# Loading the front weights at once, subtracting them on VectorE, and row sums on ScalarE in the time-mix stage

## The chip, the core and the metric

The kernel runs on one core of one Trainium2 chip. The metric is the device time of one launch in microseconds (us), taken as the median of several runs. Below, PE is TensorE, DVE is VectorE, ACT is ScalarE, POOL is GpSimd and SP is SyncE.

## The reference

Two layers work on x, 2048 rows (8 sequences of 256) of 512 numbers. Only the first half of the first layer is touched by the change:

```python
x = x + wkv(time_decay, time_first, k=_layernorm(x), v=ctx)     # a scan over the 256 steps
y = _layernorm(x)
shared = (y @ sw1.T) * square(relu(y @ swg.T)) @ sw2.T
latent, probas = y @ Wdown.T, sigmoid(y @ Wg.T)                 # top 8 of 16 experts
x = x + shared + (sum over experts of w_e * expert_e(latent)) @ Wup.T
```

with `_layernorm(x) = (x - mean) / sqrt(var + 1e-5)` over the 512 numbers of a row. An attention with its own feed-forward of 16 experts follows; both are the same in the two kernels.

## The kernel before, in words

`mix_stage` computes the scan, the second norm, the logits, the latent and the shared part. Barriers stand before and after it, and each engine runs one instruction stream whose order is written out by hand; semaphores tie the streams together. The 2048 rows are four groups g = 0 to 3 of 4 tiles of 128 rows. For one group the work goes as follows.

- First norm: DVE takes mean and variance of each row (`statistics(g, 0)`, lines 435 and 438), POOL makes the reciprocal root and the offset from them in four tiny instructions (`rstds`, lines 274 to 282), ACT writes the normed rows (`normed_rows(g, 0)`, line 333), PE turns them, and ACT takes exp of them (`keys`, line 318).
- Scan: DVE multiplies by the context (448), scans the denominator (453) and the numerator (458), adds the present step to each (466, 476), and after a reciprocal made by ACT through Ln and Exp (`guesses`, 324 and 326) forms the quotient in six instructions (`quotient`, 487 to 490). PE turns the result (626) and DVE adds it to x (`add`, 496).
- Second norm: DVE statistics (`statistics(g, 1)`), POOL, ACT (`normed_rows(g, 1)`), PE, then a split of each number into a high and a low part (ACT 340, DVE 503), because every product is made of three matmuls: high by high, low by high, high by low.
- Products: the logits (12 matmuls), whose result ACT copies (`logit`, 345) for PE to turn (645), then the latent (12) and the hidden layer of the shared part (48). ACT makes relu and square (`squares`, 357 and 359), DVE the product and its split (`hidden`, 541 to 545), PE the rows (24), DVE the last addition (551).

The stages of neighbouring groups are laid over each other: the products of group g - 1 run on PE while DVE and ACT are at the scan of group g.

The weights of this stage need the split too. Six parts (four of 656 columns of `w_front`, two of 512 of `sw2_t`) pass through a buffer of two places, `w_raw`. ACT issues the loads (those of parts 0 and 1 between 1.9 and 2.8 us), copies the high part (`weight_hi`, 381), POOL subtracts it from the raw numbers (`split_weights`, 287), and only then may the place be loaded again. All this stands in ACT's and POOL's streams ahead of the work of group 0 that follows the keys. SP loads x group by group and ctx, each waiting for the one before.

Of the kernel before, what the change touches and what calls it, by code (L numbers as in the profile page):

```python
# [30 lines left out]
GT = 4  # L31
# [82 lines left out]
def mix_stage(nc, kept, io):  # L114
# [17 lines left out]
    HALVES = 2  # L132

    with ExitStack() as ctx:
# [3 lines left out]
        raw = sb("w_raw", [P, 2, C_ROUTE + E0])  # L138
# [50 lines left out]
        small_loaded, w_loaded = sem("small_loaded"), [sem("w_loaded_even"), sem("w_loaded_odd")]  # L189
# [27 lines left out]

        def load_weights(eng, n):
            src = io["w_front"][n * P:(n + 1) * P, :] if n < KD else io["sw2_t"][(n - KD) * P:(n - KD + 1) * P, :]
            eng.dma_start(raw[:, n % 2, 0:weight_parts[n][2]], src).then_inc(w_loaded[n % 2], 16)  # L220
# [14 lines left out]
        @block.sync  # L235
        def _(sp):
            x_in = io["x"].rearrange("(n p) d -> p n d", p=P)
            ctx_in = io["ctx_t"].rearrange("(c p) t -> p c t", p=P)

            def load_ctx(g):  # L240
                sp.dma_start(ctx_t[:, :, :], ctx_in[:, :, g * GW:(g + 1) * GW]).then_inc(ctx_loaded, 16)

            for g in range(NG):
                sp.dma_start(kept.x[:, g * GT:(g + 1) * GT, :], x_in[:, g * GT:(g + 1) * GT, :]
                             ).then_inc(x_loaded, 16)
                if g == 0:
# [12 lines left out]
            sp.wait_ge(gate_stored, 16)  # L259

        @block.gpsimd
        def _(pool):
# [21 lines left out]
            def split_weights():  # L284
                for n, (hi, lo, width) in enumerate(weight_parts):
                    pool.wait_ge(w_hi_ready, n + 1)
                    pool.tensor_tensor(lo, raw[:, n % 2, 0:width], whole(hi), ALU.subtract).then_inc(w_lo_ready, 1)

            rstds(0, 0)
            split_weights()  # L290
            for g in range(NG):
                if g + 1 < NG:
                    rstds(g + 1, 0)
# [3 lines left out]
        def _(act):  # L297
# [76 lines left out]

            def weight_hi(n):
                if n > 1:
                    act.wait_ge(w_lo_ready, n - 1)
                    load_weights(act, n)
                act.wait_ge(w_loaded[n % 2], 16 * (n // 2) + 16)
                hi, _, width = weight_parts[n]  # L380
                act.activation(hi, raw[:, n % 2, 0:width], ACT.Copy).then_inc(w_hi_ready, 1)

            normed_rows(0, 0)
            keys(0)
            for n in range(len(weight_parts)):
                weight_hi(n)
            for g in range(NG):
                if g > 0:
                    second_norm(g - 1)
                    logit(g - 1)  # L390
# [3 lines left out]
                if g + 1 < NG:  # L394
                    normed_rows(g + 1, 0)
# [3 lines left out]
                if g + 1 < NG:  # L399
                    keys(g + 1)  # L400
                normed_rows(g, 1)
# [9 lines left out]
        def _(dve):  # L411
# [5 lines left out]
            def set_up():  # L417
# [9 lines left out]
                dve.wait_ge(set_dve, 5 + KD)  # L427

# [126 lines left out]
            set_up()  # L555
            for g in range(NG):
# [9 lines left out]
                if g + 1 < NG:  # L566
                    statistics(g + 1, 0)
# [5 lines left out]
                for c in range(KD):  # L573
                    add(g, c)
                statistics(g, 1)
# [1811 lines left out]
```

## Time and profile before

| what | us |
|---|---|
| median of 3 runs (1066.31 to 1068.91) | 1067.31 |
| the profiled execution itself | 1067.41 |
| its span, first to last instruction | 1065.4 |
| PE busy | 917.2 (86%) |
| DVE busy | 719.5 (68%) |
| ACT busy | 478.1 (45%) |
| POOL busy | 377.8 (35%) |
| `mix_stage` ends: first instruction of the next stage on POOL | 229.9 |

The span leaves out about 2.0 us that lie around it. The shares are those of the whole kernel. The change lies in the first 230 us, whose shares are others: PE does nothing there before 12.6 us and between 17.3 and 48.7 us.

### The profile page before, as it was taken

How to read it: one execution, taken by the hardware profiler on the slowest of the kernel's cores; microseconds unless marked ns; L12 is line 12 of the kernel's file. 1: busy time of each engine (PE TensorE's matmuls, PEld its weight loads, DVE VectorE, ACT ScalarE, POOL GpSimd, SP SyncE). 2: the span in 40 equal slices, each digit the busy share in tenths (PEclk: the TensorE clock that was granted, in tenths of full speed). 3: DMA queues.
4: the chain of work that ended last, by engine and by line, in shares of the span. 5: the costliest groups of instructions: out<-in, count | busy, mean ns of one | idle time of the engine just before them, and what ended most of it. 6: DMA issues, size and time to landing. Idle time of an engine off the chain costs nothing. (4 is left out here: it accounts for less than half of the span.)

```text
span 1065.4 us, 14971 instructions
## 1 busy us (share of the span) xinstructions
PE 917.2 (86%) x4445; PEld 724.7 (68%) x4447; DVE 719.5 (68%) x1243; ACT 478.1 (45%) x842; POOL 377.8 (35%) x329
## 2 busy tenths in 40 slices
PE   1148677799999999998789798699889999999998
PEld 1137565678878778786577577577667777777686
DVE  5968989847677776777643477589767454545467
ACT  3425353348888888887233446245521111101121
POOL 4521020017877878776200000212401222222074
PEclk9998888899999999999799999889899999999999
DMA  6210200031322212120200120301312667764377
GB/s 214 93 40 1 70 1 0 1 135 64 109 76 86 108 54 108 65 97 0 70 1 1 39 80 1 118 3 40 119 67 103 208 225 251 246 215 135 109 234 240
DMA packets 36728, 101.90 MB, mean 96 GB/s; under 512 B 5121, under 2 KB 5633, under 8 KB 34113
## 3 DMA queue, kind: packets, MB, share of 16 engines
q1 hardware_dynamic: 22304, 66.49, 17.7%
q0 software_dynamic: 6320, 20.71, 6.5%
q10 hardware_dynamic: 8064, 14.21, 3.7%
q8 instruction: 20, 0.33, 0.1%
q14 instruction: 20, 0.16, 0.0%
HBM read 80.56 MB, written 20.84 MB: 95 GB/s over the span
## 5 line engine op out<-in xcount | busy, mean ns | idle before, releaser
L798 POOL TENSOR_TENSOR expert_hid<-expert_prod,expert_gates 128x512 f32<-128x512 f32 x128 | 206.4, 1618 | 64.1 <-DVE expert_w_lo L852 32.5
L865 DVE TENSOR_TENSOR expert_prod<-up,expert_relu 128x512 f32<-128x512 f32 x128 | 88.4, 691 | 80.2 <-ACT expert_relu L828 72.1
L1779 POOL DMA_INDIRECT route_rows<-xn_scratch,slot_token x47 | 44.7, 952 | 185.7 <-PE turn L2168 135.8
L856 DVE TENSOR_TENSOR expert_hidp_lo<-expert_hid,expert_hidp_hi 128x512 fp32r<-128x512 f32 x128 | 101.7, 795 | 0.1
L1831 ACT ACTIVATE route_rows<-up 128x256 f32<-128x256 f32 x47 | 18.1, 385 | 169.2 <-PE up L2181 169.2
L823 ACT ACTIVATE expert_relu<-gate 128x512 f32<-128x512 f32 x128 | 76.2, 595 | 32.1 <-PE gate L61 30.7
L816 ACT ACTIVATE expert_hidp_hi<-expert_hid 128x512 fp32r<-128x512 f32 x128 | 80.4, 628 | 20.8 <-POOL expert_hid L798 18.1
L2191 PE MATMUL row<-w_ring,route_rows 128*128 x188 | 88.3, 593 | 0.0
L828 ACT ACTIVATE expert_relu<-expert_relu 128x512 f32<-128x512 f32 x128 | 79.5, 621 | 0.1
L2017 DVE COPY route_rows<-row 128x512 f32<-128x512 f32 x47 | 32.5, 692 | 41.7 <-PE row L2191 41.7
L59 PE MATMUL out<-xnt_hi,w_front_hi 128*128 128x512 f32 x96 | 41.6, 433 | 18.4 <-issue 16.9
L274 POOL TENSOR_SCALAR vareps<-meanvar 128x4 f32<-128x4 f32 x8 | 6.5, 808 | 135.6 <-DVE meanvar L438 135.6
L59 PE MATMUL gate<-latent_p_hi,expert_w_hi 128*128 128x512 f32 x128 | 51.9, 406 | 1.5 <-DVE expert_prod L865 0.6
L910 PE MATMUL acc<-expert_hidp_hi,expert_w_hi 128*128 128x512 f32 x128 | 50.5, 395 | 3.0 <-DVE expert_hidp_lo L856 3.0
L910 PE MATMUL acc<-expert_hidp_hi,expert_w_lo 128*128 128x512 f32 x128 | 50.3, 393 | 0.0
L910 PE MATMUL acc<-expert_hidp_lo,expert_w_hi 128*128 128x512 f32 x128 | 50.1, 391 | 0.0
L60 PE MATMUL gate<-latent_p_lo,expert_w_hi 128*128 128x512 f32 x128 | 49.9, 390 | 0.0
L61 PE MATMUL gate<-latent_p_hi,expert_w_lo 128*128 128x512 f32 x128 | 49.9, 390 | 0.0
L59 PE MATMUL up<-latent_p_hi,expert_w_hi 128*128 128x512 f32 x128 | 49.9, 390 | 0.0
L61 PE MATMUL up<-latent_p_hi,expert_w_lo 128*128 128x512 f32 x128 | 49.9, 389 | 0.0
L60 PE MATMUL up<-latent_p_lo,expert_w_hi 128*128 128x512 f32 x128 | 49.8, 389 | 0.0
L333 ACT ACTIVATE xn<-x_rows,minus_mean_rstd,rstd 128x512 f32<-128x512 f32 x32 | 23.5, 804 | 55.1 <-POOL minus_mean_rstd L282 55.1
(374 smaller groups left out, 2451.3 us busy)
## 6 DMA issues: line engine op xcount, KB each, us to landing
expert_gates<-gate_scratch SPq DMA_DIRECT2D x16, 1024.0 KB, 5.4
y_scratch<-route_rows ACTq DMA_DIRECT2D x47, 256.0 KB
w_ring<-in_wrt_up SPq DMA_DIRECT2D x16, 512.0 KB, 3.9
w_ring<-in_wrt_down SPq DMA_DIRECT2D x16, 512.0 KB, 5.5
expert_raw<-in_experts SPq DMA_DIRECT2D x16, 384.0 KB, 3.0
x_rows<-in_x SPq DMA_DIRECT2D x4, 1024.0 KB, 5.2
ctx_t<-in_ctx_t SPq DMA_DIRECT2D x4, 1024.0 KB, 5.4
ctx_raw<-in_ctx_t SPq DMA_DIRECT2D x4, 1024.0 KB, 4.7
```

What stands on the lines that cost most here:

```text
L59: pe.matmul(out, w[0], x[0], start=first, stop=False)
L60: pe.matmul(out, w[0], x[1], start=False, stop=False)
L61: return pe.matmul(out, w[1], x[0], start=False, stop=last)
L798: pool.tensor_tensor(hid[:, m % 4], prod[:, m % 2], gates[:, i, g * GW:(g + 1) * GW], ALU.mult).then_inc(hid_ready, 1)
L816: act.activation(hidp[0][:, m % 4], hid[:, m % 4], ACT.Copy).then_inc(hid_hi, 1)
L823: act.activation(relu[:, m % 2], gate_bank[m % 2][:, :], ACT.Relu).then_inc(relu_done, 1)
L828: act.activation(relu2[:, m % 2], relu[:, m % 2], ACT.Square).then_inc(relu2_ready, 1)
L856: dve.tensor_tensor(hidp[1][:, m % 4], hid[:, m % 4], whole(hidp[0][:, m % 4]), ALU.subtract).then_inc(hid_lo, 1)
L865: dve.tensor_tensor(prod[:, m % 2], up_bank[m % 2][:, :], relu2[:, m % 2], ALU.mult).then_inc(prod_ready, 1)
L910: done = pe.matmul(acc[g][:, :], w[a][:, :], h[b], start=False, stop=False, skip_group_check=True)
L1779: pool.indirect_dma_start(rows[:, s % 2, :], None, kept.xn_dram, bass.IndirectOffsetOnAxis(slot_token[:, s:s + 1], 0)).then_inc(fetched[s ...
L2191: done = pe.matmul(row_bank[i][:, :], mid_t[i][:, j], w_ring[:, bass.ds(place, 1), CU + j * D:CU + (j + 1) * D] .rearrange("p o m -> p (o ...
```

## The change

Four things are changed, all inside `mix_stage`.

1. Weights: each of the six parts has a place of its own. Parts 0 and 1 keep `w_raw`; parts 2 to 5 are loaded into buffers that are not in use yet (`xn` of the second norm and `shared_relu2`). ACT issues the first two as before; SP issues the other four right after the first x, ahead of ctx. The high copies of parts 0 and 1 move ahead of the first normed rows. ACT no longer waits for the subtractions, except once, ahead of `normed_rows(0, 1)`, which writes `xn` again.
2. The low parts are subtracted by DVE: parts 0 and 1 after its set-up, parts 2 to 5 between its second and third addition of group 0. POOL's `split_weights` is gone.
3. First norm of groups 1 to 3: DVE's `statistics(g + 1, 0)` is gone. ACT sums each row (Identity with an accumulated output), POOL turns the sums into minus the mean, ACT sums the squares of (x - mean), and POOL goes on from there. Both passes write `xn[0]`, which nobody reads.
4. ACT's `squares(g - 1, ...)` stand ahead of `normed_rows(g + 1, 0)` instead of behind it.

```diff
+        flat_rows = xn[1][:, :, :].rearrange("p i d -> p (i d)")
+        raw = [first_raw[:, n, :] for n in range(W_EARLY)]
+        raw += [flat_rows[:, n * W_RAW:(n + 1) * W_RAW] for n in range(KD - W_EARLY)]
+        raw += [relu2[:, j, :] for j in range(HJ)]
...
                 if g == 0:
                     sp.wait_ge(x_loaded, 16)
+                    for n in range(W_EARLY, len(weight_parts)):
+                        load_weights(sp, n)
                     load_ctx(0)
...
+            def first_rstds(g):
+
+                pool.wait_ge(summed, g * GT)
+                pool.tensor_scalar(minus_mean[:, 0], row_sums[:, :], -1.0 / D, None, ALU.mult).then_inc(mean_ready, 1)
+                pool.wait_ge(squared, g * GT)
+                pool.tensor_scalar(vareps[:, 0], row_squares[:, :], 1.0 / D, LN_EPS, ALU.mult, ALU.add
+                                   ).then_inc(vareps_ready[0], 1)
...
+            def row_statistics(g):
+
+                act.wait_ge(x_loaded, g * 16 + 16)
+                for i in range(GT):
+                    act.wait_ge(turned[0], (g - 1) * GT + i + 1)
+                    act.activation(xn[0][:, i, :], kept.x[:, g * GT + i, :], ACT.Identity,
+                                   accum_out=row_sums[:, i:i + 1]).then_inc(summed, 1)
+                act.wait_ge(mean_ready, g)
+                for i in range(GT):
+                    act.wait_ge(summed, (g - 1) * GT + i + 1)
+                    act.activation(xn[0][:, i, :], kept.x[:, g * GT + i, :], ACT.Square, bias=minus_mean[:, 0, i:i + 1],
+                                   accum_out=row_squares[:, i:i + 1]).then_inc(squared, 1)
...
             def weight_hi(n):
-                if n > 1:
-                    act.wait_ge(w_lo_ready, n - 1)
-                    load_weights(act, n)
-                act.wait_ge(w_loaded[n % 2], 16 * (n // 2) + 16)
...
                     second_norm(g - 1)
+                if g + 1 < NG:
+                    row_statistics(g + 1)
+                if g > 0:
                     logit(g - 1)
...
+            def weights_low(parts):
+                for n in parts:
+                    hi, lo, _ = weight_parts[n]
+                    dve.wait_ge(w_hi_ready, n + 1)
+                    dve.tensor_tensor(lo, raw[n], whole(hi), ALU.subtract).then_inc(w_lo_ready, 1)
...
-                if g + 1 < NG:
-                    statistics(g + 1, 0)
                 quotient(g, 0)
                 quotient(g, 1)
...
                 for c in range(KD):
                     add(g, c)
+                    if g == 0 and c == 1:
+                        weights_low(range(W_EARLY, len(weight_parts)))
```

DVE in group 0, before, from the quotient's second half to the scan of group 1 (`y` is the turned quotient):

```order
L487 TENSOR_TENSOR wkv_num<-wkv_num,wkv_guess 128x1024
L488 TENSOR_TENSOR wkv_den<-wkv_den,wkv_guess 128x1024
L490 SCALAR_TENSOR_TENSOR wkv_num<-wkv_den,wkv_num 128x1024
L496 TENSOR_TENSOR x_rows<-x_rows,y 128x4x128 x4
L435 BN_STATS stats<-x_rows 128x6 x4
```

The same place now (lines are those of the changed kernel):

```order
L528 TENSOR_TENSOR wkv_num<-wkv_num,wkv_guess 128x1024
L529 TENSOR_TENSOR wkv_den<-wkv_den,wkv_guess 128x1024
L531 SCALAR_TENSOR_TENSOR wkv_num<-wkv_den,wkv_num 128x1024
L537 TENSOR_TENSOR x_rows<-x_rows,y 128x4x128 x2
L468 TENSOR_TENSOR w_front_lo<-xn,w_front_hi 128x656 x2
L468 TENSOR_TENSOR w_shared_down_lo<-shared_relu,w_shared_down_hi 128x512 x2
L537 TENSOR_TENSOR x_rows<-x_rows,y 128x4x128 x2
L476 BN_STATS stats<-x_rows 128x6 x4
```

Four subtractions stand between the second and the third addition. ACT before, from the second norm of group 0 to the keys of group 2 (one pair of Ln and Exp of four is shown):

```order
L340 ACTIVATE xnt_hi<-y 128x4x128 x2
L345 ACTIVATE logit_t<-out 16x512
L349 ACTIVATE exp_minus_logit<-out 128x64
L353 ACTIVATE latent<-out 128x512
L324 ACTIVATE wkv_guess<-wkv_den,range_fix 128x512
L326 ACTIVATE wkv_guess<-wkv_guess,u_minus 128x512
...
L333 ACTIVATE xn<-x_rows,minus_mean_rstd,rstd 128x512 x4
L357 ACTIVATE shared_relu<-out 128x512
L359 ACTIVATE shared_relu<-shared_relu 128x512
...
L318 ACTIVATE wkv_den<-turn,minus_shift 128x4x128 x4
```

and now:

```order
L358 ACTIVATE xnt_hi<-y 128x4x128 x2
L398 ACTIVATE xn,row_sums<-x_rows 128x512 x4
L403 ACTIVATE xn,row_squares<-x_rows,minus_mean 128x512 x4
L363 ACTIVATE logit_t<-out 16x512
L367 ACTIVATE exp_minus_logit<-out 128x64
L371 ACTIVATE latent<-out 128x512
L342 ACTIVATE wkv_guess<-wkv_den,range_fix 128x512
...
L375 ACTIVATE shared_relu<-out 128x512
L377 ACTIVATE shared_relu<-shared_relu 128x512
...
L351 ACTIVATE xn<-x_rows,minus_mean_rstd,rstd 128x512 x4
L336 ACTIVATE wkv_den<-turn,minus_shift 128x4x128 x4
```

Eight new instructions stand ahead of the copy of the logits, and the shared squares have moved ahead of the normed rows. The first part of SP's queue, now:

```order
L253 DMA x_rows<-in_x 128x4x512
L229 DMA xn<-in_w_front 128x656 x2
L229 DMA shared_relu<-in_sw_t 128x512 x2
L250 DMA ctx_t<-in_ctx_t 128x4x512
L253 DMA x_rows<-in_x 128x4x512 x3
```

Four loads stand ahead of ctx that ACT issued one by one before.

## Rows read from the trace of the kernel before

**Rows 1.** Busy time by stretch: us, then PE, PEld, DVE, ACT, POOL, clock, DMA.

```profile
18.00:44.00 26.00, 0.00 (x0) 0.00 (x0) 25.68 (x18) 9.11 (x15) 19.22 (x6) 1.00 0.50 167
```

**Rows 2.** DVE, group 0: start, us, instruction, idle before it.

```profile
18.14 2.29 DVE L448 TENSOR_TENSOR wkv_num<-wkv_den,ctx_t 128x2048 f32<-128x2048 f32 x1 [7.29 <-ACT wkv_den L318]
20.35 5.79 DVE L453 TENSOR_TENSOR_SCAN wkv_den_state<-wkv_decays,wkv_den 128x2048 f32<-128x2048 f32 x1
...
42.45 2.47 DVE L435 BATCH_NORM_STATS2 stats<-x_rows 128x6 f32<-128x512 f32 x4
...
45.11 1.19 DVE L487 TENSOR_TENSOR wkv_num<-wkv_num,wkv_guess 128x1024 f32<-128x1024 f32 x1
...
56.41 0.69 DVE L496 TENSOR_TENSOR x_rows<-x_rows,y 128x512 f32<-128x512 f32 x1 [2.98 <-PE y L626]
...
57.98 2.47 DVE L435 BATCH_NORM_STATS2 stats<-x_rows 128x6 f32<-128x512 f32 x4
```

**Rows 3.** POOL: subtractions of the weights, and two of the norms' tiny ones.

```profile
18.72 15.94 POOL L287 TENSOR_TENSOR w_front_lo<-w_raw,w_front_hi 128x656 fp32r<-128x656 f32 x4 [7.15 <-ACT w_front_hi L381]
...
63.08 4.18 POOL L276 TENSOR_SCALAR minus_mean<-meanvar 128x4 f32<-128x4 f32 x1
...
107.15 0.23 POOL L276 TENSOR_SCALAR minus_mean<-meanvar 128x4 f32<-128x4 f32 x1
```

**Rows 4.** DVE, groups 1 and 2.

```profile
62.83 4.42 DVE L453 TENSOR_TENSOR_SCAN wkv_den_state<-wkv_decays,wkv_den 128x2048 f32<-128x2048 f32 x1
...
74.54 4.42 DVE L458 TENSOR_TENSOR_SCAN wkv_num_state<-wkv_decays,wkv_num 128x2048 f32<-128x2048 f32 x1
...
81.82 0.17 DVE L469 COPY wkv_den<-wkv_first_den 128x8 f32<-128x8 f32 x1
...
85.08 2.47 DVE L435 BATCH_NORM_STATS2 stats<-x_rows 128x6 f32<-128x512 f32 x4
...
87.75 1.19 DVE L487 TENSOR_TENSOR wkv_num<-wkv_num,wkv_guess 128x1024 f32<-128x1024 f32 x1
...
96.68 0.69 DVE L541 TENSOR_TENSOR shared_hid<-out,shared_relu 128x512 f32<-128x512 f32 x1 [1.81 <-ACT shared_relu L359]
...
104.00 2.47 DVE L435 BATCH_NORM_STATS2 stats<-x_rows 128x6 f32<-128x512 f32 x4
...
132.92 1.19 DVE L487 TENSOR_TENSOR wkv_num<-wkv_num,wkv_guess 128x1024 f32<-128x1024 f32 x1
```

**Rows 5.** ACT: weight copies, group 1's second norm, logits and first guess, group 2's.

```profile
17.90 1.38 ACT L381 ACTIVATE w_front_hi<-w_raw 128x656 fp32r<-128x656 f32 x2
...
73.28 0.60 ACT L340 ACTIVATE xnt_hi<-y 128x512 fp32r<-128x512 f32 x1 [0.20 <-PE y L617]
79.70 0.59 ACT L345 ACTIVATE logit_t<-out 16x512 f32<-16x512 f32 x1 [5.83 <-PE out L61]
...
84.28 0.71 ACT L324 ACTIVATE wkv_guess<-wkv_den,range_fix 128x512 f32<-128x512 f32 x1
...
129.05 0.72 ACT L324 ACTIVATE wkv_guess<-wkv_den,range_fix 128x512 f32<-128x512 f32 x1
```

**Rows 6.** SP's queue: start, us of its issues; then the six loads of `w_raw`.

```profile
6.12 0.38 SPq L241 DMA_DIRECT2D ctx_t<-in_ctx_t  x1
12.96 10.86 SPq L244 DMA_DIRECT2D x_rows<-in_x  x3
...
DMA to landing us min/median/max: 2.4/2.7/6.2
```

**Rows 7.** PE after an idle stretch.

```profile
188.29 1.94 PE L626 MATMUL y<-ident,wkv_num 128*128 128x128 f32 x8 [3.10 <-issue]
```

**Rows 8.** Busy time by stretch, columns as in rows 1.

```profile
103.00:106.00 3.00, 3.00 (x9) 2.36 (x8) 2.80 (x6) 0.00 (x0) 0.00 (x0) 0.50 0.00 0
106.60:109.60 3.00, 3.00 (x15) 2.46 (x14) 2.09 (x6) 0.79 (x2) 1.70 (x4) 1.00 0.00 0
188.30:191.30 3.00, 3.00 (x11) 2.72 (x12) 2.17 (x4) 0.00 (x0) 0.00 (x0) 0.50 0.02 5
```

More of the change, by code:

```diff
@@ L132, in mix_stage @@
     HALVES = 2
+    W_RAW, W_EARLY = C_ROUTE + E0, 2
     with ExitStack() as ctx:
@@ L137, in mix_stage @@
         front = mem.pair("w_front", [P, KD, C_ALL])
-        raw = sb("w_raw", [P, 2, C_ROUTE + E0])
+        first_raw = sb("w_raw", [P, 2, W_RAW])
+        row_sums, row_squares = sb("row_sums", [P, GT]), sb("row_squares", [P, GT])
         shared_down = mem.pair("w_shared_down", [P, HJ, D])
@@ L188, in mix_stage @@
         x_loaded, ctx_loaded = sem("x_loaded"), sem("ctx_loaded")
-        small_loaded, w_loaded = sem("small_loaded"), [sem("w_loaded_even"), sem("w_loaded_odd")]
+        small_loaded, w_loaded = sem("small_loaded"), [sem(f"w_loaded{n}") for n in range(KD + HJ)]
+        summed, mean_ready, squared = sem("rows_summed"), sem("mean_ready"), sem("rows_squared")
         w_hi_ready, w_lo_ready = sem("w_hi_ready"), sem("w_lo_ready")
@@ L282, in rstds @@
                 pool.tensor_tensor(offset[:, norm], minus_mean[:, norm], rstd[:, norm], ALU.mult).then_inc(offset_ready[norm], 1)
[L284 to L287, printed above, removed]
+            def first_rstds(g):
[4 more added lines that the diff above has]
+                                   ).then_inc(vareps_ready[0], 1)
+                pool.wait_ge(vareps_ready[0], g + 2)
+                pool.wait_ge(normed[0], g * GT)
+                pool.tensor_tensor(rstd[:, 0], vareps[:, 0], minus_half[:, :], ALU.pow).then_inc(rstd_ready[0], 1)
+                pool.wait_ge(rstd_ready[0], g + 1)
+                pool.tensor_tensor(offset[:, 0], minus_mean[:, 0], rstd[:, 0], ALU.mult).then_inc(offset_ready[0], 1)
             rstds(0, 0)
-            split_weights()
             for g in range(NG):
                 if g + 1 < NG:
-                    rstds(g + 1, 0)
+                    first_rstds(g + 1)
                 rstds(g, 1)
@@ L373, in latent_hi @@
                     act.activation(kept.latp[0][:, part], kept.latent[:, part], ACT.Copy).then_inc(lat_hi, 1)
-            def weight_hi(n):
-                if n > 1:
-                    act.wait_ge(w_lo_ready, n - 1)
-                    load_weights(act, n)
-                act.wait_ge(w_loaded[n % 2], 16 * (n // 2) + 16)
-                hi, _, width = weight_parts[n]
-                act.activation(hi, raw[:, n % 2, 0:width], ACT.Copy).then_inc(w_hi_ready, 1)
+            def row_statistics(g):
[9 more added lines that the diff above has]
+                                   accum_out=row_squares[:, i:i + 1]).then_inc(squared, 1)
+            def weight_hi(n):
+                act.wait_ge(w_loaded[n], 16)
+                act.activation(weight_parts[n][0], raw[n], ACT.Copy).then_inc(w_hi_ready, 1)
+            for n in range(W_EARLY):
+                weight_hi(n)
             normed_rows(0, 0)
             keys(0)
-            for n in range(len(weight_parts)):
+            for n in range(W_EARLY, len(weight_parts)):
                 weight_hi(n)
@@ L399, in _ @@
                 if g + 1 < NG:
+                    normed_rows(g + 1, 0)
+                if g + 1 < NG:
                     keys(g + 1)
+                if g == 0:
+                    act.wait_ge(w_lo_ready, len(weight_parts))
                 normed_rows(g, 1)
@@ L555, in _ @@
             set_up()
+            weights_low(range(W_EARLY))
             for g in range(NG):
```

4 lines of the change are left out of this document (1 added, 3 removed).

## Prediction, made before the changed kernel was run

> **What bounds the kernel now.** I read first the busy time by stretch, to see where the touched stage stands idle. In the 26 us from 18 to 44 PE does nothing, DVE is busy for 25.68, and POOL for 19.22 [rows 1]. So DVE bounds the beginning, and what lies there on the path is one to one in the total, since a barrier ends the stage and the rest of the kernel is the same code. The page's chain of waits is of no use here: it is followed back from the last instruction and does not reach this stage.
>
> Second the timeline of DVE. The reader is to see that the same work has two prices. From the start of the numerator's scan to the start of the next statistics group 1 takes 85.08 - 74.54 = 10.54 us [rows 4]; a scan takes 4.42. In group 0 the scan of the denominator takes 5.79, and the whole from the multiply at 18.14 to the statistics at 42.45 takes 24.31 [rows 2]. POOL is then subtracting weights: four subtractions fill 15.94 us [rows 3]. The reverse is in the same rows: a POOL instruction on 128x4 numbers takes 0.23 us beside a DVE addition that reads PSUM, and 4.18 when it begins inside a scan (62.83 to 67.25), at whose end it is through [rows 3, 4]. I read this as: an instruction of DVE with two SBUF inputs and one of POOL exclude each other for their whole length.
>
> Third ACT and PE, for who releases DVE later on: in group 1 DVE waits 1.81 us for the shared squares [rows 4], and the logits, their turning and the latent stand on ACT ahead of the guesses that the quotient needs [rows 5].
>
> **Start of group 0.** ACT now copies parts 0 and 1 ahead of the first normed rows (issued by 2.8 us, landed at most 6.2 later, so by 9.0; two copies 1.38) [rows 5, 6]. That ends near 10.7, and the normed rows start only at 11.7, so it costs nothing. DVE's two subtractions begin near 10.9, when POOL has still one tiny instruction of the norm to do; it can wait for one or two of them (0.9 each, below). Bounds 0 and +1.7; I take **+0.35**, one partly met.
>
> ctx lands later. It was issued at 6.12 and landed at 12.96, the three x loads behind it 5.2 us apart [rows 6]. Now 1168 KB go ahead of it. By the pace of the x loads (1024 KB in 5.2) they cost 5.9 at most, by that of ctx with parts 0 and 1 (1680 KB in 6.84) 4.8: it lands at 17.7 to 18.9, and the multiply wants it at 18.14 + 0.35 = 18.5. Bounds 0 and +0.4; I take 0.
>
> **POOL gone from the scans.** Multiply 18.5, denominator's scan 2.21 later, numerator's 4.33 after that (4.42, less the 0.09 by which an instruction overlaps the next), and 10.54 to the end of the numerators: 17.1 in place of 24.3, **-7.2** [rows 2, 4]. The loads and high copies of parts 2 to 5 are hidden: ACT has nothing else there.
>
> **Statistics gone from DVE in group 0.** 42.45 to 45.11 [rows 2]: **-2.65**, if ACT delivers the guesses in time. ACT now has 8 new instructions. x of group 1 lands about 5.2 behind ctx, near 23; four sums of about 0.75 end near 26, inside the numerator's scan (25.0 to 29.4). POOL's mean waits for the end of that scan, so the squares run from 29.5 to 32.5. The denominator is ready 81.82 + 0.17 - 74.54 = 7.45 behind the start of that scan [rows 4], at 32.5: no loss, but no slack. The second guess is ready 2.75 later, at 35.3, and DVE arrives at 35.6.
>
> The price of a sum or square: the nearest rows are the Ln with a scale from SBUF, 0.71 [rows 5], for 512 numbers. No row has an accumulated output. From below it costs nothing more; from above I put a second short instruction of a quarter of a microsecond, as POOL's tiny one takes 0.23 [rows 3]. I take 0.75 from start to start, nearer the first. The Trainium skill (ScalarE activation tables: per-element evaluation and per-set limits, section What a function is on this engine) says that the accumulator works the same whichever table is read, and that with the same operands the instruction costs the same. By that alone the price would be 0.71 less the overlap, about 0.6, and the total 0.6 us lower.
>
> **Four subtractions between the additions.** DVE had waited 2.98 us there for PE [rows 2]. An instruction of 512 columns takes 0.69 [rows 2], one of 656 in proportion 0.88, together 3.1, less four overlaps 2.8. They fill that wait. **-0.2** with the small wait behind. If the cover is gone (PE is earlier relative to DVE), they cost up to 2.8. ACT's new wait on them, ahead of the second normed rows, is met before the statistics that these rows need anyway. So group 0's second statistics begin at 57.98 - 9.7 = 48.3.
>
> **Group 1.** All that follows is 9.7 earlier; I use the old clock times. The second norm ends at 73.9, the four sums at 76.9, inside the numerator's scan (74.54 to 78.87). POOL's mean comes at 79.0, the squares end at 82.0, and ACT copies the logits at 82.0 instead of 79.70: +2.35. From there to the first guess 4.58 [rows 5], and two guesses of two instructions 2.75: the quotient starts at 89.4 instead of 87.75, **+1.65**. With the statistics gone DVE would be ready at 85.1: it now waits for ACT, four microseconds of idle time.
>
> PE waits meanwhile 3 us between the logits and their turning. The nearest row is its idle stretch of 3.10 before 188.29, after which the granted clock is 0.50 [rows 7, 8]. At 0.50, the 1.2 GHz level, 9 matmuls fall in 3 us, at 1.00 15 [rows 8]; 6 of 0.21 are 1.3 us. Bounds 0 (it stays at 2.4 GHz) and 2.6 (low for 6 us). I take **+1.3**, since the one row of such a length shows the fall.
>
> The Trainium skill (ScalarE: Activation LUTs, section Rules for kernel authors) advises VectorE, not ScalarE, for additions and products. The rows show 2.65 us on DVE against eight times 0.75 on ACT, so by that rule the move is a loss; that holds only where ACT is the later one, which here is group 1, and its price is the +1.65 above.
>
> The squares of the shared part now follow the guesses directly. The guesses end 8 instructions after their start, at 84.28 + 2.35 + 5.6 = 92.2, the first square by 93.6; the quotient, seven microseconds long, ends at 96.5 (both 1.3 later with the low clock). The wait of 1.81 goes, **-1.8** [rows 4]. Next in line is PE's last shared matmul, needed by the second product only. The normed rows and keys of group 2, put behind, are wanted by PE after the turned quotient; they are about 1 us before it.
>
> **Group 2.** The sums and squares of group 3 lie ahead of the logits with some 4 us to spare, since DVE's split reads PSUM just when POOL wants the mean. The quotient had started at 132.92 behind the statistics; the second guess is ready at 129.05 + 2.75 = 131.8 [rows 4, 5]: **-1.1**. The wait for the squares is there a second time (the same shape, 1.8): **-1.8**. Group 3 and the tail have no first norm ahead of them and keep their length.
>
> **Sum.** +0.35 - 7.2 - 2.65 - 0.2 = -9.7; group 1 +1.65 + 1.3 - 1.8 = +1.15; group 2 -2.9. Together -11.45. The profiled execution took 1067.41 us (2.0 outside the span), the median of the runs is 1067.31: 0.1 apart, so 1067.4 - 11.4 = **1056.0**.
>
> **Rivals.**
>
> *The clock does not fall in group 1.* For it: one row of such a gap is thin evidence, and this one may come out shorter than 3 us. Against: that row. -12.75, time 1054.7.
>
> *POOL's mean slips in early*, because a tiny instruction with one input need not wait for a scan. Then the logits are not late, PE does not wait, and group 1 gives -0.7 - 1.8: -15.1, time 1052.3. Against it stands the 4.18 us row, the very same kind of instruction.
>
> *ACT is dearer.* Accumulation costs 0.25 more: four squares in group 0 and four in group 1 are on the path, +2.0; and the clock stays low for 6 us, +1.3. Time 1059.3. For it: group 0 has no slack. Against: nothing in the trace, as no row shows an accumulated output.
>
> *Slower than before: ACT becomes the bound.* The same place, the squares ahead of the guesses in group 0 and of the logits in group 1. At a price p the two passes cost 8 (p - 0.75); they eat the whole gain at p = 2.2 us, beyond which the kernel is slower (p = 2.5: 1058 + 12 = about 1070). It would need an instruction three times as long as the longest ACT one on 512 columns shown.
>
> *The gain is given back behind the stage*, by other levels of the clock in the later stages, or by a wait at their start. The work there is the same; at most some 1.3 us per fall. More than 8 us of that would mean no change, 1065.
>
> **How the numbers follow.** Forecast 0.40; the clock stays high 0.22; ACT dearer 0.20; early mean 0.08; given back 0.07; slower 0.03. The range from 1051.5 to 1060.5 holds the first four with an allowance of about 1 us at each end. A measurement of this kernel can't tell less than 0.3%, 3.2 us, from no change: faster means below 1064.1. The first four cases and some of the fifth lie there: 0.92; same 0.05; slower 0.03.
>
> **What would show it.** In the new profile: scans of group 0 of 4.4 us and no POOL work there; the group 0 statistics of the second norm near 48.3; POOL's `minus_mean` from `row_sums` lengthened to about the end of a scan in groups 0 and 1; the ACT copy of the logits near 72.3 in group 1 with DVE idle for about 4 us ahead of the quotient and PE idle for 3 us ahead of the turned logits; the clock at 0.50 behind that; no DVE wait for the shared squares; the next stage starting near 218.4. I am wrong if the subtractions push the additions, if ctx releases the first multiply later than 19, or if ACT rows with an accumulated output take a microsecond.

## The result, and the profile after

| | before | after |
|---|---|---|
| median of the runs, us | 1067.78 (1066.31 to 1068.91) | 1054.08 (1052.32 to 1054.71) |
| profiled execution, us | 1067.41 | 1054.51 |
| its span | 1065.4 | 1052.8 |
| DVE, ACT, POOL busy | 719.5, 478.1, 377.8 | 707.4, 493.8, 357.5 |
| next stage's first instruction on POOL | 229.86 | 215.44 |

The ratio of the medians is 0.9871, with a 95% interval from 0.9856 to 0.9885: 13.7 us gained, where 11.4 had been forecast. The same kernel run a second time gave 1054.47 us, ratio 0.9866 [0.9844, 0.9888].

> The changed kernel itself, beside the three that follow, for their comparison: 1053 to 1055, with the same landmarks in its trace (second statistics of groups 0 to 3 at 48.0, 95.6, 136.8 and 177.9 us, next stage at 215.4), except where the granted clock changes at other times.

First the stretch that was read first before. The timeline of DVE in the changed kernel (start, duration, instruction, idle time before it and what ended it):

```profile
18.50 2.29 DVE L489 TENSOR_TENSOR wkv_num<-wkv_den,ctx_t 128x2048 f32<-128x2048 f32 x1 [5.75 <-ACT wkv_den L336]
20.71 4.42 DVE L494 TENSOR_TENSOR_SCAN wkv_den_state<-wkv_decays,wkv_den 128x2048 f32<-128x2048 f32 x1
25.05 4.40 DVE L499 TENSOR_TENSOR_SCAN wkv_num_state<-wkv_decays,wkv_num 128x2048 f32<-128x2048 f32 x1
...
35.57 1.22 DVE L528 TENSOR_TENSOR wkv_num<-wkv_num,wkv_guess 128x1024 f32<-128x1024 f32 x1
...
43.83 1.59 DVE L468 TENSOR_TENSOR w_front_lo<-xn,w_front_hi 128x656 fp32r<-128x656 f32 x2
45.34 1.29 DVE L468 TENSOR_TENSOR w_shared_down_lo<-shared_relu,w_shared_down_hi 128x512 fp32r<-128x512 f32 x2
46.54 1.42 DVE L537 TENSOR_TENSOR x_rows<-x_rows,y 128x512 f32<-128x512 f32 x2
47.99 2.47 DVE L476 BATCH_NORM_STATS2 stats<-x_rows 128x6 f32<-128x512 f32 x4
...
81.94 1.23 DVE L528 TENSOR_TENSOR wkv_num<-wkv_num,wkv_guess 128x1024 f32<-128x1024 f32 x1 [6.81 <-ACT wkv_guess L344]
...
94.28 1.29 DVE L537 TENSOR_TENSOR x_rows<-x_rows,y 128x512 f32<-128x512 f32 x2 [0.17 <-PE y L668]
95.60 2.47 DVE L476 BATCH_NORM_STATS2 stats<-x_rows 128x6 f32<-128x512 f32 x4
```

Scans of 4.4 us stand where 5.79 stood [rows 2]; 35.57 - 18.50 = 17.07 us from the multiply to the quotient, where 26.97 had been (2.65 of that the statistics); the four subtractions fill the place of the 2.98 us wait, and the statistics come at 47.99, not 57.98. In group 1 DVE then stands idle for 6.81 us.

The timeline of POOL in the same kernel:

```profile
24.25 0.90 POOL L298 TENSOR_SCALAR minus_mean<-row_sums 128x4 f32<-128x4 f32 x1 [12.20 <-ACT xn L398]
...
66.48 2.57 POOL L298 TENSOR_SCALAR minus_mean<-row_sums 128x4 f32<-128x4 f32 x1 [7.81 <-ACT xn L398]
...
107.80 0.23 POOL L298 TENSOR_SCALAR minus_mean<-row_sums 128x4 f32<-128x4 f32 x1 [7.42 <-ACT xn L398]
```

One instruction, three durations. The first is through at 25.15, where the denominator's scan ends (20.71 + 4.42 = 25.13). The second starts inside the numerator's scan and is locked out for 2.57 us. The third falls on DVE work that reads PSUM, as [rows 3] had it.

ACT in group 1, after:

```profile
66.20 0.19 ACT L398 ACTIVATION_READ_ACCUMULATOR xn<-x_rows 128x1 f32 x1
69.08 0.72 ACT L403 ACTIVATE xn<-x_rows,minus_mean 128x512 f32<-128x512 f32 x1 [2.69 <-POOL minus_mean L298]
...
71.92 0.57 ACT L363 ACTIVATE logit_t<-out 16x512 f32<-16x512 f32 x1
...
78.51 0.60 ACT L371 ACTIVATE latent<-out 128x512 f32<-128x512 f32 x1 [5.10 <-PE out L61]
```

and PE beside it:

```profile
72.54 0.61 PE L687 MATMUL out<-ident,logit_t 16*128 16x16 f32 x4 [3.23 <-ACT logit_t L363]
...
91.91 1.21 PE L659 MATMUL turn<-ident,xn 128*128 128x128 f32 x8 [0.49 <-ACT wkv_den L336]
93.61 1.23 PE L668 MATMUL y<-ident,wkv_num 128*128 128x128 f32 x8 [0.49 <-issue]
```

The chain of the lost time is here in order: the mean waits for the scan, the squares for the mean, the copy of the logits for the squares, PE for the copy (3.23 us), the latent for PE (5.10), and the guesses stand behind the latent. Why PE took so long is in the granted clock. Two stretches of after (us, then PE, PEld, DVE, ACT, POOL, clock, DMA):

```profile
72.00:78.00 6.00, 5.46 (x16) 4.36 (x17) 3.05 (x7) 0.71 (x3) 2.05 (x3) 0.50 0.01 3
...
94.00:102.00 8.00, 7.02 (x36) 5.26 (x34) 7.52 (x16) 1.59 (x3) 1.70 (x4) 1.00 0.00 0
```

From 71.2, inside the gap, to 78.0 the clock is 0.50, its 1.2 GHz level. The second row is the place that answers to the 0.50 row of [rows 8]: it is at 1.00 now.

The sum, piece by piece, by the starts of the second norm's statistics (groups 0 to 3: 57.98, 104.00, 149.16, 190.99 before; 47.99, 95.60, 136.76, 177.92 after) and of the next stage:

| piece | forecast | profiled run |
|---|---|---|
| up to the statistics of group 0 | -9.7 | 47.99 - 57.98 = -9.99 |
| group 1 | +1.15 | 47.61 - 46.02 = +1.59 |
| group 2 | -2.9 | 41.16 - 45.16 = -4.00 |
| group 3 | 0 | 41.16 - 41.83 = -0.67 |
| from there to the next stage | 0 | 37.52 - 38.87 = -1.35 |
| together | -11.45 | -14.42 |
| span | -11.4 | -12.6 |

The last piece is no property of the change: the same kernel profiled a second time took 39.84 us there, and its next stage began at 217.55. The granted clock was low in that run from 187.3 to 194.2, and high in the first one.

### The profile page after: what moved, and what is told of

Its sections match the earlier page's. It is cut to its first block and busy times, and to the rows that moved or that the text cites. A ratio compares the mean times of both kernels' runs of the same rounds, so it can differ in the third digit from the quotient of the medians.

```text
span 1052.8 us, 15007 instructions
## 1 busy us (share of the span) xinstructions
PE 915.0 (87%) x4445; PEld 722.2 (69%) x4447; DVE 707.4 (67%) x1225; ACT 493.8 (47%) x890; POOL 357.5 (34%) x323
## 3 DMA queue, kind: packets, MB, share of 16 engines
q0 software_dynamic: 6320, 20.71, 6.8%
## 5 line engine op out<-in xcount | busy, mean ns | idle before, releaser
L840 POOL TENSOR_TENSOR expert_hid<-expert_prod,expert_gates 128x512 f32<-128x512 f32 x128 | 205.9, 1614 | 64.9 <-DVE expert_w_lo L894 32.5
L2059 DVE COPY route_rows<-row 128x512 f32<-128x512 f32 x47 | 32.5, 692 | 42.1 <-PE row L2233 42.1
L2233 PEld LDWEIGHTS row<-w_ring,route_rows 128*128 128x128 f32 x188 | 32.2, 191 | 22.9 <-issue 22.9
L2223 PE MATMUL up<-route_rows,hid 128*128 128x128 f32 x384 | 46.8, 275 | 0.0
```

The source lines that it names most:

```text
L840: pool.tensor_tensor(hid[:, m % 4], prod[:, m % 2], gates[:, i, g * GW:(g + 1) * GW], ALU.mult).then_inc(hid_ready, 1)
L2223: done = pe.matmul(up_bank[i][:, j * P:(j + 1) * P], w_slot[i][:, col:col + P], xt[i][:, k], start=(k == 0), stop=(k == KD - 1))
L2233: done = pe.matmul(row_bank[i][:, :], mid_t[i][:, j], w_ring[:, bass.ds(place, 1), CU + j * D:CU + (j + 1) * D] .rearrange("p o m -> p (o ...
```

## The experiments

The medians of one kernel differ by up to 1.2 us from one set of runs to the next (1049.63 and 1048.48 for e7), so a total tells only the larger effects; the starts of the statistics and quotients in the traces tell the finer ones. These starts have an offset of their own: DVE's first statistics wait for the first load of x, and start at 6.40 us in the profile of the changed kernel, at 6.13 in that of the kernel before, and between 6.04 and 6.48 in the others. All edits are against the changed kernel. "Gap" and "wait" below are idle times in brackets in the traces.

**1. The subtractions back on POOL** (`e1`). The loads at once and the high copies stay.

```diff
+            for n, (hi, lo, _) in enumerate(weight_parts):
+                pool.wait_ge(w_hi_ready, n + 1)
+                pool.tensor_tensor(lo, raw[n], whole(hi), ALU.subtract).then_inc(w_lo_ready, 1)
...
-            weights_low(range(W_EARLY))
...
-                    if g == 0 and c == 1:
-                        weights_low(range(W_EARLY, len(weight_parts)))
```

> The changed kernel, but POOL subtracts all six low parts again, right after its first norm; loads and everything else stay as changed. Theory (a two-input DVE instruction and a POOL instruction exclude each other): POOL's last four subtractions alternate with the multiply and the scans, the DVE stretch 18.5 to 35.6 us grows by about 4 to 6 us, and POOL comes to the mean of the row sums only near 37 us, so the guesses of group 0 start near 40 instead of 32.5. Total about 7 us above the changed kernel, 1061. Rival (the scans of 5.8 us before came from something else, such as the transfers of that time): scans stay at 4.4 us, total 1054 to 1055.

Measured: 1057.97 us, ratio 0.9909 [0.9886, 0.9933]. Timeline of DVE, then of POOL, in this kernel:

```profile
20.62 5.79 DVE L497 TENSOR_TENSOR_SCAN wkv_den_state<-wkv_decays,wkv_den 128x2048 f32<-128x2048 f32 x1
26.33 5.72 DVE L502 TENSOR_TENSOR_SCAN wkv_num_state<-wkv_decays,wkv_num 128x2048 f32<-128x2048 f32 x1
...
40.75 1.23 DVE L531 TENSOR_TENSOR wkv_num<-wkv_num,wkv_guess 128x1024 f32<-128x1024 f32 x1 [0.63 <-ACT wkv_guess L347]
```

```profile
18.99 8.78 POOL L311 TENSOR_TENSOR w_front_lo<-xn,w_front_hi 128x656 fp32r<-128x656 f32 x2 [3.99 <-ACT w_front_hi L411]
27.73 6.60 POOL L311 TENSOR_TENSOR w_shared_down_lo<-shared_relu,w_shared_down_hi 128x512 fp32r<-128x512 f32 x2
```

With POOL subtracting, the scans are 5.79 and 5.72 again, and the quotient of group 0 starts at 40.75, not 35.57. So the 4.4 us scans are the absence of POOL's work, not of the loads' waits. The statistics of group 0 start 5.2 us later than in the changed kernel and the next stage 5.0 later (220.49). Of the edits undone alone this is the one that costs most, though less than the 7 us expected (3.9 by the medians). From the multiply to the quotient it takes 40.75 - 18.41 = 22.34 us; the kernel before took 26.97 - 2.65 = 24.32 without its statistics. So of the 7.25 us won there 5.3 are POOL's absence, and the other 2.0 come with the loads and copies that this kernel keeps; no run undoes those alone.

**2, 3 and 4. Statistics and order, each undone alone, and both** (`e2`, `e3`, `e4`).

```diff
 # e2: the first norm's statistics on DVE again
-                    first_rstds(g + 1)
+                    rstds(g + 1, 0)
...
-                if g + 1 < NG:
-                    row_statistics(g + 1)
...
+                if g + 1 < NG:
+                    statistics(g + 1, 0)
 # e3: normed rows ahead of the shared squares again; e4 is e2 and e3 together
+                if g + 1 < NG:
+                    normed_rows(g + 1, 0)
...
-                if g + 1 < NG:
-                    normed_rows(g + 1, 0)
```

> The changed kernel, but mean and variance of the first norm are taken by DVE for all groups as before the change; ACT sums nothing. Theory (the gain of 2.7 us in group 0 is given back in group 1, where squares and a fallen clock delay the quotient by 4 us more than the statistics would): group 0 +2.7, group 1 -4.2, group 2 about 0, so 1.5 us below the changed kernel, 1052.5. Rival (DVE is the bound in each group, so each statistics costs 2.7): 1059 to 1062.

> The changed kernel, but the normed rows of the next group stand ahead of the shared squares on ACT again. Theory A (the prediction's term: the order alone removed the wait of DVE for the squares, 1.8 us in groups 1 and 2): 3.6 us above the changed kernel, 1057.7, with that wait back. Theory B (the wait came from the rows' own wait for POOL, which is gone because sums and squares are done early): DVE does not wait, total as the changed kernel within 0.5, 1054.

> The kernel before with the weights part of the change alone (six loads at once, subtractions on DVE); statistics on DVE, rows ahead of squares. Theory: the scans of group 0 shrink to 4.4 us and nothing else moves, -7.2 + 0.35 - 0.2 = -7 us against the kernel before, 1060.5. Rival (the weights give all of the gain, the rest nothing): 1054.

| | us | ratio | wait for the shared squares, groups 1 and 2 | statistics of group 3 | next stage |
|---|---|---|---|---|---|
| after | 1054.08 | 0.9871 [0.9856, 0.9885] | none | 177.92 | 215.44 |
| e2 | 1056.49 | 0.9902 [0.9881, 0.9924] | none | 176.52 | 216.38 |
| e3 | 1053.38 | 0.9879 [0.9852, 0.9906] | none | 176.42 | 215.24 |
| e4 | 1061.55 | 0.9945 [0.9928, 0.9962] | 2.94, 1.81 | 185.20 | 224.26 |

DVE in e4 shows the two waits:

```profile
90.43 0.69 DVE L580 TENSOR_TENSOR shared_hid<-out,shared_relu 128x512 f32<-128x512 f32 x1 [2.94 <-ACT shared_relu L377]
...
135.83 0.69 DVE L580 TENSOR_TENSOR shared_hid<-out,shared_relu 128x512 f32<-128x512 f32 x1 [1.81 <-ACT shared_relu L377]
```

With neither, the waits are there, and the statistics of group 3 come 7.3 us later than after; with either one alone they are gone. So the two edits are not additive: each removes the same wait. Experiment 4 is also the weights' part by itself: by the medians it gains about 6 us of the 13.7, near the 7 expected, and the pair the rest. What the wait was made of stands in the timeline of ACT of e4:

```profile
86.33 2.93 ACT L351 ACTIVATE xn<-x_rows,minus_mean_rstd,rstd 128x512 f32<-128x512 f32 x4 [5.68 <-POOL minus_mean_rstd L293]
89.16 0.57 ACT L375 ACTIVATE shared_relu<-out 128x512 f32<-128x512 f32 x1
```

ACT idles 5.68 us for POOL's offset, which POOL can form only from DVE's late statistics, and the squares queue behind that. In e2 the squares pass ahead of the waiting rows; in e3 the offset is ready early because the sums were ACT's. In e3 the rows follow the last guess without idle time (83.37, straight behind 82.74), and the old order does no harm. The experiment showed this, not the forecast, which gave the whole 1.8 to the order. That e3 is 1.5 us ahead of the changed kernel at the statistics of group 3 is no merit of the old order: 1.1 of it was there at the quotient of group 1 (80.81), ahead of the place of the edit, because the low clock behind the gap was shorter in that run (the latent came after a wait of 4.04 us, not 5.10).

The price of ACT's statistics also shows here. e2 keeps them on DVE: its quotient of group 0 starts at 37.89 (2.3 us later than after), and of group 1 at 80.58 (1.4 us earlier). From group 1 on e2 is 1.4 us ahead of the changed kernel at every statistics, of which 0.3 lie in the first load (6.06 against 6.40). This is what had been expected of the stage. The total had been expected at 1052.5, and it missed: in the profiled run of e2 its clock was low in the tail, from 186.2 to 193.0, as in the second profile of the changed kernel. So these runs do not rank the two; beside the new order they show no gain from moving the statistics to ACT in this way.

**5. The squares without the mean** (`e5`). ACT squares x itself and does not wait for POOL's mean; the variance is therefore not the reference's.

```diff
-                act.wait_ge(mean_ready, g)
...
-                    act.activation(xn[0][:, i, :], kept.x[:, g * GT + i, :], ACT.Square, bias=minus_mean[:, 0, i:i + 1],
+                    act.activation(xn[0][:, i, :], kept.x[:, g * GT + i, :], ACT.Square,
```

> The changed kernel, but the squares are those of x, not of x minus the mean, and do not wait for POOL (so the variance it uses is the mean square). Theory (POOL's mean is locked out by the scan of group 1 and holds ACT for 2.7 us; the gap that this makes on PE costs the clock): the logits of group 1 are copied at 69.4 instead of 71.9, PE's gap falls from 3.2 to 0.7 us, the clock stays at 1.00, and the quotient of group 1 starts near 77.1 instead of 81.9: 4.8 us below the changed kernel, 1049.3. Rival (the squares' own length is what delays): the quotient starts only about 1 us earlier.

Measured: 1049.68 us, ratio 0.9823 [0.9803, 0.9842]. Timelines of ACT and of POOL:

```profile
68.49 0.57 ACT L363 ACTIVATE logit_t<-out 16x512 f32<-16x512 f32 x1
...
74.12 0.60 ACT L371 ACTIVATE latent<-out 128x512 f32<-128x512 f32 x1 [4.32 <-PE out L61]
```

```profile
66.22 2.59 POOL L298 TENSOR_SCALAR minus_mean<-row_sums 128x4 f32<-128x4 f32 x1 [7.78 <-ACT xn L398]
```

POOL's mean is locked out as before (2.59), but nobody waits for it: the logits are copied 3.4 us earlier, and the quotient of group 1 starts at 77.54, 4.4 earlier. The locked-out mean is the head of the chain, and worth 4 us. One part of the expectation failed: PE's gap was to fall to 0.7 us and the clock to stay at 1.00. The gap was still 1.48, and behind it the clock fell for about 3.4 us: the latent came after a wait of 4.32 us, where 2.77 is the time at the full clock.

**6. Filler matmuls in PE's gap** (`e6`). Fourteen matmuls write a bank that nobody reads, behind the logits of group 0; the wait for the mean stays.

```diff
+                if g == 0:
+                    for n in range(14):
+                        pe.matmul(out_bank[2][:, :], front[0][:, n % KD, 0:P], xnt[0][:, n % KD, :], start=True, stop=True)
```

> The changed kernel, but PE runs 14 matmuls of 512 columns, whose result is overwritten, between the logits of group 0 and their turning, where it idles for 3.2 us. Theory (the idle stretch lets the clock fall, and that costs the latent matmuls 2.3 us): clock 1.00 from 68 us on, the latent copied 2.8 instead of 5.1 us behind the last exp of the logits, quotient of group 1 at 79.6, total 2.3 us below the changed kernel, 1051.8. Rival (the clock falls for another reason, or the delay of the latent is ACT's): no change, or later by the length of the added matmuls.

Measured: 1053.61 us, ratio 0.9857 [0.9833, 0.9881]; stretches of this kernel, then PE and ACT:

```profile
66.00:72.00 6.00, 4.68 (x21) 3.43 (x19) 5.89 (x9) 3.38 (x9) 2.85 (x3) 1.00 0.00 0
72.00:78.00 6.00, 5.92 (x28) 4.87 (x29) 2.62 (x5) 2.69 (x6) 1.76 (x2) 1.00 0.00 0
```

```profile
72.08 0.42 PE L690 MATMUL out<-ident,logit_t 16*128 16x16 f32 x4 [1.40 <-ACT logit_t L363]
```

```profile
75.53 0.60 ACT L371 ACTIVATE latent<-out 128x512 f32<-128x512 f32 x1 [2.77 <-PE out L61]
```

The logits are copied at 71.46, 0.46 earlier (0.3 of it in the first load); the clock stays at 1.00 where it was 0.50 in the changed kernel (28 matmuls in those 6 us, not 16), the wait before the latent is 2.77 and not 5.10, and the quotient starts at 78.96, not 81.94: 2.5 of the 3.0 us are the clock's. With the gap filled the clock did not fall, and of the 6.81 us of DVE's wait the clock made 2.5. The total does not resolve it: a gain of 2.3 us had been expected, 0.9 were measured. This is one profile, so the others at the same place belong beside it. PE's idle time ahead of the turned logits of group 1, and ACT's wait for the latent, which is 2.77 at the full clock:

| | PE idle | wait for the latent |
|---|---|---|
| after, and its second profile | 3.23, 2.96 | 5.10, 5.19 |
| e1, e3 | 2.75, 2.74 | 4.02, 4.04 |
| e5 | 1.48 | 4.32 |
| e6 | 1.40 | 2.77 |
| e2, e7 twice, e8 | 0.68 | 2.77 or 2.78 |

The clock fell in each of these profiles with 1.48 us of idle time or more and in none with less. But e5 and e6 differ by 0.08 us only, so the length of this gap cannot be all that decides; and the price of a fall lies between 1.3 and 2.4 us, with gaps of 2.74 and 2.96 us on its two sides. What sets it is open.

**7. Sums and squares in ACT's idle time** (`e7`, run twice). From group 2 on they stand behind the keys of the group before, where ACT waits for POOL anyway; POOL's mean moves ahead of the second norm.

```diff
-                if g + 1 < NG:
-                    row_statistics(g + 1)
+                if g == 0:
+                    row_statistics(1)
...
+                if g + 2 < NG:
+                    row_statistics(g + 2)
...
+            first_means(1)
+            first_rstds(1)
...
-                if g + 1 < NG:
-                    first_rstds(g + 1)
+                if g + 2 < NG:
+                    first_means(g + 2)
                 rstds(g, 1)
+                if g + 2 < NG:
+                    first_rstds(g + 2)
```

> The changed kernel with sums and squares for groups 2 and 3 moved on ACT from ahead of the logits to right behind the keys of the group before, ahead of the second norm's rows, where ACT idled 12 and 6.6 us; POOL takes the mean at that time, when DVE adds from PSUM. All of the computation is kept. Theory: logits of group 1 at 69.5, quotient at 77 instead of 81.9, no gap on PE: 4.9 us below the changed kernel, 1049.2. Rival (ACT's second normed rows or POOL's second norm are pushed back by it, since POOL's remaining instructions of the first norm compete with the scan): second norm of group 0 later by up to 1.7 us, total 1051.

> The kernel with sums and squares behind the keys once more, beside the next one, for their comparison: 1049.6, next stage at 211.1 us give or take the clock.

Measured: 1049.63 us, 0.9813 [0.9792, 0.9834], and again 1048.48, 0.9826 [0.9809, 0.9842]. The two intervals lie below those of the changed kernel, the second one barely (0.9842 against 0.9844). POOL, then ACT, then DVE, in the second run:

```profile
48.41 0.24 POOL L297 TENSOR_SCALAR minus_mean<-row_sums 128x4 f32<-128x4 f32 x1 [17.77 <-ACT xn L403]
50.46 2.18 POOL L285 TENSOR_SCALAR vareps<-meanvar 128x4 f32<-128x4 f32 x1 [1.81 <-DVE meanvar L486]
52.72 4.19 POOL L287 TENSOR_SCALAR minus_mean<-meanvar 128x4 f32<-128x4 f32 x1
```

```profile
69.35 0.59 ACT L368 ACTIVATE logit_t<-out 16x512 f32<-16x512 f32 x1 [5.78 <-PE out L61]
```

```profile
76.88 1.23 DVE L535 TENSOR_TENSOR wkv_num<-wkv_num,wkv_guess 128x1024 f32<-128x1024 f32 x1 [2.13 <-ACT wkv_guess L349]
```

The mean takes 0.24 us, the logits are copied as soon as PE has them, the clock does not fall, DVE waits 2.13 instead of 6.81, and the next stage starts at 211.32. All four edits are kept, the third in another place, and the kernel beats both others. The mean falls on DVE's statistics here, which read one SBUF input, and not on the additions from PSUM that had been expected:

```profile
47.62 2.47 DVE L483 BATCH_NORM_STATS2 stats<-x_rows 128x6 f32<-128x512 f32 x4
```

In the same rows the next cost is seen: two tiny POOL instructions of the second norm still take 2.18 and 4.19 us, since DVE is at the multiply and the scan.

**8. DVE waits for POOL** (`e8`), on top of e7:

```diff
                 statistics(g, 1)
+                if g == 0:
+                    dve.wait_ge(offset_ready[1], 1)
```

> The kernel with sums and squares behind the keys, plus one wait: after the second statistics of group 0 DVE waits until POOL has made the four tiny instructions of the second norm, instead of starting the multiply and the scan of group 1, which lock POOL out for 2.2 and 4.2 us. Theory (exclusion): DVE idles about 1.9 us, POOL is done at 52.4 instead of 58.4, the second normed rows start 6 us earlier, and DVE's wait of 5 us for the turned rows behind the scan goes: logits and quotient of group 1 are 3.0 us earlier, total 1046.6. Rival (a wait added on the busiest engine costs what it lasts): 1051.5.

Measured: 1048.97 us, ratio 0.9824 [0.9810, 0.9839]. POOL and DVE:

```profile
50.52 0.23 POOL L285 TENSOR_SCALAR vareps<-meanvar 128x4 f32<-128x4 f32 x1 [1.80 <-DVE meanvar L486]
50.82 0.23 POOL L287 TENSOR_SCALAR minus_mean<-meanvar 128x4 f32<-128x4 f32 x1
```

```profile
52.48 2.29 DVE L496 TENSOR_TENSOR wkv_num<-wkv_den,ctx_t 128x2048 f32<-128x2048 f32 x1 [2.05 <-POOL minus_mean_rstd L293]
...
73.60 1.23 DVE L535 TENSOR_TENSOR wkv_num<-wkv_num,wkv_guess 128x1024 f32<-128x1024 f32 x1 [1.70 <-ACT wkv_guess L349]
```

DVE idles 2.05 us for the added wait, POOL's two instructions take 0.23 each, and the quotient starts 3.3 us earlier than in the second run of e7. That shows the exclusion from the other side. The next stage starts 2.9 us earlier (208.38), yet the spans are 1046.4 and 1046.7, and of the 3.0 us expected of the total nothing is seen. Stretches of e8, then of e7's second run, at the end of the experts and around the second layer's norms (columns as above):

```profile
460.00:490.00 30.00, 24.49 (x91) 17.69 (x90) 21.55 (x32) 19.72 (x37) 20.07 (x15) 0.89 0.07 26
...
700.00:735.00 35.00, 31.85 (x157) 27.03 (x156) 30.15 (x60) 21.79 (x36) 11.95 (x28) 0.95 0.17 62
735.00:781.00 46.00, 39.69 (x178) 30.34 (x178) 32.57 (x108) 15.91 (x27) 7.02 (x8) 0.93 0.24 91
```

```profile
460.00:490.00 30.00, 25.78 (x102) 19.14 (x101) 22.19 (x32) 21.43 (x39) 19.78 (x14) 0.94 0.06 19
...
700.00:735.00 35.00, 31.69 (x157) 26.09 (x156) 30.29 (x60) 20.25 (x35) 13.39 (x32) 1.00 0.16 60
735.00:781.00 46.00, 38.89 (x188) 30.47 (x188) 34.23 (x111) 17.41 (x29) 7.05 (x8) 0.96 0.25 91
```

By the same DVE instruction in both traces e8's lead is 2.6 us at 483 and 1.4 at 489, again 2.5 at 720 (regained while its clock was the higher one, 0.98 against 0.94 from 560 to 640) and 0.5 at 780. Over the stretches of loss e8's clock is the lower one. That ties the loss to the clock in time; it does not show that starting earlier makes the clock fall, as one profile of each kernel cannot tell that from chance. From the start of the next stage to the end of the span takes between 835.4 and 838.1 us in the twelve profiles of this document, 835.4 and 837.0 in the two of e7 alone and 838.0 in e8. So 2.9 us in the stage are hardly more than what the rest of the kernel varies by.

## Why the prediction was right, and where a step of it missed

The time, 1056.0, was 1.9 us above the median, within the range, and the largest terms came out as worked. By the time alone the rival in which the clock does not fall (1054.7) fits better; the trace rules it out, since the clock did fall in group 1. That the time is near is in part luck, as several smaller terms missed in opposite directions.

- **Start of group 0**: forecast +0.35, measured 18.50 - 18.14 = +0.36, but by luck. 0.27 of it are there before any edit acts: the first load of x releases DVE at 6.40 instead of 6.13, and in the second profile of the changed kernel at 6.09. The mechanism forecast, POOL's last tiny instruction waiting for DVE's first subtraction, is there and smaller: 0.42 us instead of 0.21. In that second profile the statistics of group 0 start at 47.68, so with an equal first load the piece is -10.3 and not -9.99. ctx did not hold the multiply up, which ACT's keys released; it landed by 16.31, when SP issues the next x, earlier than the bounds of 17.7 and 18.9.
- **POOL gone from the scans**: 17.1 forecast, 17.07 measured from the multiply to the quotient, statistics gone included. Experiment 1 shows the cause.
- **ACT's price**: 0.75 was taken. The accumulated output costs a second instruction, the bound from above, of 0.19 us, but the two overlap: from start to start a sum takes 0.61 and a square 0.70. The case of a dearer ACT fell. The sentence of the Trainium skill that the prediction draws on here (ScalarE activation tables: per-element evaluation and per-set limits, section What a function is on this engine) compares functions that have the same operands; that an accumulated output adds nothing was a step beyond it, and the 0.6 worked out by that step stands beside the measured 0.61 and 0.70.
- **Group 0 has no slack**: this step missed. I had x of group 1 land near 23 and the four sums end near 26, inside the numerator's scan. The first sum started at 21.61 and the last ended at 24.2, inside the denominator's, so the mean got through at 25.15, the squares were finished by 28.1 and the first guess was not waited for. The squares then had 4.4 us to spare before the denominator was ready (28.1 to 32.5), without a gain, since DVE was the later one either way.
- **Four subtractions in the wait**: -0.2 forecast. They and the additions run from 43.83 to 47.97 without a gap; statistics 0.3 us earlier than forecast.
- **Group 1, the logits**: forecast at 72.3, measured 71.92, by the mechanism named; experiment 5 confirms it.
- **Group 1, the clock**: right mechanism, undersized for this run. I took +1.3 for 3 us at 0.50. The clock stayed at 0.50 for 6.8 us, and the latent came 5.10 - 2.77 = 2.3 later, near the bound of 2.6. DVE's wait was 6.81 and not 4. Experiment 6 gives 2.5 for the term. In e1 and e3, whose gap is nearly the same, the term is the forecast 1.3 (4.04 - 2.77); it has no fixed size.
- **The wait for the shared squares**: the size is right, 1.8 in each of groups 1 and 2. The reason is only half of it: experiments 2 to 4 show that ACT's statistics alone would have removed it too.
- **Groups 2 and 3, the clock**: this step was missing, and it is most of the difference between -2.9 and -4.00. The sum has no term for the granted clock behind the quotients: it let the levels stand as before, without a reason, and that is what failed. From the quotient to the statistics takes 16.24 - 13.66 = 2.58 us less in group 2, of which 1.8 are the wait; in group 3, where there was no such wait, 14.37 - 13.66 = 0.71 less. In e4, which has the wait, the same stretch of group 1 without it is 97.75 - 80.38 - 2.94 = 14.43. The 0.7 to 0.8 go with the clock: low where 14.4 was measured, high where it is 13.7. In groups 1 and 2 PE's idle time ahead of the second half of the turned rows also shrank: 1.87 and 2.25 us before, 0.49 after, 3.71 in e4. In group 3 it did not (3.10 before, 3.06 after), and there the fall only came later: at 188.0 before, ahead of the turned quotient, which then took 1.94 us [rows 7]; at 177.0 after, behind it (1.23 us). What in group 3 moved the fall is open.
- **Given back behind the stage**: the sum had none; a rival had some 1.3 us per fall of the clock. The lead of 14.4 us at the next stage is still 14.25 when SP's last run of output rows begins (1004.93 against 1019.18), but from there to the end of the span takes 47.9 us and not 46.2. Over that part the granted clock is 0.98, against 1.00 before. In the second profile of the changed kernel the last part takes 46.7 at 0.99, so its length varies from run to run.

So the errors had opposite signs: 1.2 us too little for the low clock of group 1, some 2.3 too little for the high clock behind the quotients of groups 1 to 3 (0.7 to 0.8 each), and in the profiled run 1.35 more gained in the stage's tail and 1.7 given back at the end. The total came near because they cancelled in part; 1.9 us stayed between 1056.0 and the median.

## What to carry to other kernels

A tiny POOL instruction that DVE or ACT waits for can cost what is left of the DVE instruction that it falls on: 2.57 and 4.19 us under the scans here, at most 0.4 more than its usual time under the four short additions of 0.7 us. Look up what DVE does at the moment when its input becomes ready, and place it on a DVE stretch that reads PSUM or takes statistics (0.23 and 0.24 us here), or leave DVE a short gap for it: e8 bought 3.3 us of the next quotient with 2.05 us of idle time.

Two edits that remove the same wait are worth it once. And when a change moves idle time of PE, forecast the granted clock anew for every group, not only where the new gap is; in this stage a fall was worth 0.7 to 2.5 us each time, and the same gap did not always have the same price.

## What the runs showed of the hardware that was not expected

- An activation with an accumulated output is two entries in the trace: the activation (0.61 to 0.72 us for 512 numbers) and an ACTIVATION_READ_ACCUMULATOR of 0.19 us. Start to start it is 0.61 for a sum and 0.70 for a square with a bias.
- POOL's instruction can slip in between two DVE instructions that follow each other without a gap: the mean of group 1 was through at 25.15, with the denominator's scan ending at 25.13 and the numerator's starting at 25.05. In e8 a reciprocal root of POOL that takes 1.04 us beside DVE work from PSUM took 5.00 under the scan.
- The exclusion is not as strict as the prediction had it ("for their whole length"). In the changed kernel's group 0 the same reciprocal root started 0.02 us ahead of DVE's four additions of the present step, which read two SBUF inputs, and both kept their usual lengths, 1.04 and 2.74 us (rows below). In group 1, started 0.20 us behind the first of them, it took 1.45. What decides between these is open.

```profile
29.52 1.04 POOL L304 TENSOR_TENSOR rstd<-vareps,minus_half 128x4 f32<-128x4 f32 x1
```

```profile
29.54 2.74 DVE L507 SCALAR_TENSOR_TENSOR wkv_den<-wkv_den_state,past_weight,wkv_den 128x512 f32<-128x512 f32 x4
```

- With fourteen matmuls without use, 3 us of them, the clock stayed at 1.00 in the one profile taken, and the path was 2.5 us shorter.
